# Inner layer norms: a variance that is summed and spread in one product, and a reciprocal root that is spread by DMA

### What is the reference?

```python
def _layernorm_cf(x, w, b):                      # over the 256 channels
    u = x.mean(1, keepdims=True)
    s = ((x - u) ** 2).mean(1, keepdims=True)
    xn = (x - u) / jnp.sqrt(s + EPS)
    return w[None, :, None, None] * xn + b[None, :, None, None]

src2 = _local_window_attn(src, ...)              # 14x14 windows, 4 cascaded heads, depthwise conv on q
x = _layernorm_cf(src + src2, norm1_w, norm1_b)
h = _conv1x1(x, Wfc1, bfc1)                      # 256 -> 2048
h = jax.nn.gelu(h, approximate=False)
h = _conv1x1(h, Wfc2, bfc2)                      # 2048 -> 256
return _layernorm_cf(x + h, norm2_w, norm2_b)
```

### What was edited?

For the inner norms, the sum of the squares (with EPS added) is split into a rounded and a remaining part on VectorE and goes through the same product by the matrix of 1/256 as the mean, which leaves the variance on every partition. ScalarE copies one row of it; a DMA turns that row to 4 tokens per partition; GpSimd takes the power; one DMA stores the result to DRAM and another reads it back to all 128 partitions; VectorE multiplies by that tile from SBUF. The one-column products, the diagonals and the spreading products of these norms go. The places of the projection and of the norms' products in a tile's blocks are set anew, with the order on VectorE, and the last tile's second norm works in `y`. The two direct norms keep their products.

```diff
-PROJ_AT = FC2_LAG
-N2_AT, N1_AT = (5, 8, 11), (6, 9, 12)
-SQ2_AT, SQ1_AT = 7, 8
+PROJ_AT = 1, 0
+N1_AT, SQ1_AT = ((5, 8), (3, 6)), (6, 4)
+N2_AT, SQ2_AT = (4, 7), 5
...
+            def turn_variance(p, which):
+                w, T = which - 1, tokens(p)
+                await_(a_var[w], rows_before(p, which) + 1)
+                sp.dma_start(vcol[w][0:T // 4, :], rstd[w][0:1, 0:T].rearrange("o (q j) -> o q j", j=4)).then_inc(s_var[w], 16)
+
+            def store_rstd(p, which):
+                w, T = which - 1, tokens(p)
+                await_((g_p1, g_p2)[w], p + 1)
+                sp.dma_start(rstd_d[w, 0:T].rearrange("(q j) -> q j", j=4), rcol[w][0:T // 4, :]).then_inc(s_row[w], 16)
+
+            def spread_rstd(p, which):
+                w, T = which - 1, tokens(p)
+                await_(s_row[w], 16 * (rows_before(p, which) + 1))
+                sp.dma_start(rstd[w][:, 0:T], rstd_d[w:w + 1, 0:T].broadcast_to([P, T])).then_inc(s_rstd[w], 16)
...
+                norms = [(c + 1, 1)] * (c + 1 < NTILES) + [(c - 1, 2)] * (1 <= c < NTILES)
+                for p, which in norms:
+                    turn_variance(p, which)
+                    store_rstd(p, which)
+                    spread_rstd(p, which)
...
-                    else:
-                        pe.matmul(out[:, 0:T], mean_w[:, :], tsum_hi[which - 1][:, 0:T], start=True, stop=False)
-                        mm = pe.matmul(out[:, 0:T], mean_w[:, :], tsum_lo[which - 1][:, 0:T], start=False, stop=True)
-                elif step == 1:
+                elif step == 1 and direct(p, which):
                     for j in range(4):
                         mm = pe.matmul(out[0:q, j:j + 1], tsum[which - 1][:, q * j:q * j + q], mean_f[:, 0:1], start=True, stop=True)
                 elif direct(p, which):
                     mm = pe.matmul(out[:, 0:T], mean_w[0:q, :].bitcast(F32), rdiag_f[0:q, 0:T], start=True, stop=True)
-                else:
-                    for n in range(2):
-                        mm = pe.matmul(out[:, 0:T], mean_w[0:q, :], rdiag[which - 1][n][0:q, 0:T], start=n == 0, stop=n == 1)
+                if not direct(p, which):
+                    pe.matmul(out[:, 0:T], mean_w[:, :], tsum_hi[which - 1][:, 0:T], start=True, stop=False)
+                    mm = pe.matmul(out[:, 0:T], mean_w[:, :], tsum_lo[which - 1][:, 0:T], start=False, stop=True)
                 mm.then_inc(done, 1)
...
-                    if p + 1 < NTILES and f == PROJ_AT:
+                    if p + 1 < NTILES and f == PROJ_AT[p > 0]:
                         proj(p + 1, 0, 1)
...
+            def copy_variance(p, which):
+                w, T = which - 1, tokens(p)
+                act.wait_ge((p_l1, p_l2)[w], stats_before(p, which) + 2)
+                act.activation(rstd[w][0:1, 0:T], stats_bank(p, which)[0:1, 0:T], ACT.Copy).then_inc(a_var[w], 1)
...
                     elif step == 4:
                         dve.wait_ge(sqs, p + 1)
-                        ins = dve.tensor_tensor(ts, s3[:, 0, :], s3[:, 1, :], ALU.add)
+                        if direct(p, which):
+                            ins = dve.tensor_tensor(ts, s3[:, 0, :], s3[:, 1, :], ALU.add)
+                        else:
+
+                            ins = dve.scalar_tensor_tensor(ts, s3[:, 0, :], EPS * KT, s3[:, 1, :], ALU.add, ALU.add)
...
             for p in range(NTILES + 1):
                 ln1, ln2 = p + 1 < NTILES, p >= 1
+                if p == 0:
+                    proj_split(1, 0, 1)
                 if ln1:
-                    proj_split(p + 1, 0, 1)
+                    add_proj(p + 1, 0, 1)
+                    norm(p + 1, 1, 0, 1, 2)
                 if ln2:
                     read_sums(p - 1)
                     norm(p - 1, 2, 0, 1, 2)
-                if ln1:
-                    add_proj(p + 1, 0, 1)
-                    norm(p + 1, 1, 0, 1, 2)
-                for parts in ((3,), (4,), (5,), (6, 7), (8,), (9, 10)):
+                for parts in ((3,), (4, 5, 6)):
+                    if ln1:
+                        norm(p + 1, 1, *parts)
                     if ln2:
                         norm(p - 1, 2, *parts)
-                    if ln1:
-                        norm(p + 1, 1, *parts)
+                if p + 2 < NTILES:
+                    proj_split(p + 2, 0, 1)
                 if ln1:
-                    norm(p + 1, 1, 11, 12)
+                    norm(p + 1, 1, 8, 9, 10, 11, 12)
+                if ln2:
+                    norm(p - 1, 2, 8, 9, 10)
...
                 pool.tensor_tensor(rcol[w][0:q, :], vcol[w][0:q, :], minus_half[0:q, :], ALU.pow).then_inc(done, 1)
-                if direct(p, which):
-                    return
-                pool.wait_ge(done, p0 + 1)
-                pool.tensor_tensor(rcol_hi[w][0:q, :], rcol[w][0:q, :], ones[0:q, :], ALU.mult).then_inc(done, 1)
-                pool.wait_ge(done, p0 + 2)
-                pool.tensor_tensor(rcol_lo[w][0:q, :], rcol[w][0:q, :], rcol_hi[w][0:q, :].bitcast(F32), ALU.subtract).then_inc(done, 1)
```

More of the change, by code:

```diff
@@ L104 @@
            LN0 + 7: (6,), LN0 + 8: (8, 9), LN0 + 9: (10,), LN0 + 10: (11, 12)}
-PARTS_STEPS = (0, 1, 2, 7)
+PARTS_STEPS = (0, 1, 2)
 def direct(p, which):
@@ L118, in norm_steps @@
 def norm_steps(p, which):
-    return [n for n in range(13 if which == 1 else 11) if not (direct(p, which) and n in PARTS_STEPS)]
+    return [n for n in range(13 if which == 1 else 11) if n != 7 and not (direct(p, which) and n in PARTS_STEPS)]
 def steps_before(p, which, n=0):
@@ L126, in steps_before, with stats_before, rows_before @@
     return done + (0 if which == 1 else 2) + sum(1 for m in norm_steps(p, which) if m < n)
-def powers_before(p, which):
-    return sum(1 if direct(q, which) else 3 for q in range(p))
+def stats_before(p, which):
+    return sum(3 if direct(q, which) else 2 for q in range(p))
+def rows_before(p, which):
+    return sum(not direct(q, which) for q in range(p))
 FC2_LAG = 3
 HRING = FC2_LAG + 2
-PROJ_AT = FC2_LAG
-N2_AT, N1_AT = (5, 8, 11), (6, 9, 12)
-SQ2_AT, SQ1_AT = 7, 8
+PROJ_AT = 1, 0
+N1_AT, SQ1_AT = ((5, 8), (3, 6)), (6, 4)
+N2_AT, SQ2_AT = (4, 7), 5
 class Turn:
@@ L242, with build @@
 TM = max(tokens(j) for j in range(NTILES))
-def build(nc, xa, relu_d, xrs, wqkv, bias, w1t, w2t, wpt, vec, ident_in, outs):
+def build(nc, xa, relu_d, rstd_d, xrs, wqkv, bias, w1t, w2t, wpt, vec, ident_in, outs):
     ctx = ExitStack()
@@ L265, in build @@
         ident = eye[0:HALF, 0:HALF]
-        small = sb("small", [P, 12])
+        small = sb("small", [P, 8])
         mean_f = small[:, 0:1]
@@ L269, in build @@
         mean_w = sb("mean_w", [P, P], F32R)
-        ones, minus_half = small[:, 4:8], small[:, 8:12]
+        minus_half = small[:, 4:8]
         x_in = [sb(f"x_in{g}", [P, GROUP, N]) for g in range(GROUPS)]
@@ L323, in build @@
         vcol, rcol = both("vcol", [P, 4]), both("rcol", [P, 4])
-        rcol_hi, rcol_lo = both("rcol_hi", [P, 4], F32R), both("rcol_lo", [P, 4], F32R)
-        rdiag = [[sb(f"rdiag_{n}{w}", [P, TM], F32R) for n in ("hi", "lo")] for w in (1, 2)]
+        rstd = both("rstd", [P, TM])
         bank = [ctx.enter_context(nc.psum_tensor(f"bank{b}", [P, 512], F32)) for b in range(8)]
@@ L368, in build @@
         g_p1, g_p2 = sem("norm1_rsqrt"), sem("norm2_rsqrt")
+        a_var, s_var, s_row, s_rstd = ([sem(f"{n}{w}") for w in (1, 2)] for n in ("variance_row", "variance_turned", "rstd_row", "rstd_spread"))
         def col(name, j=0):
@@ L387, in tap_in_psum, with last_r @@
             return padded(QROW * (k // 5) + k % 5)
+        def last_r(p):
+            return y if p == NTILES - 1 else r
         def proj_bank(p, c):
@@ L447, in store_last_tile @@
                         await_(v_l2, steps_before(NTILES - 1, 2, 11))
-                    sp.dma_start(outs[k][p - FIRST[k]][:, half * T:(half + 1) * T], r[:, half * T:(half + 1) * T]).then_inc(s_out, 16)
+                    sp.dma_start(outs[k][p - FIRST[k]][:, half * T:(half + 1) * T], y[:, half * T:(half + 1) * T]).then_inc(s_out, 16)
+            def turn_variance(p, which):
[10 more added lines that the diff above has]
+                sp.dma_start(rstd[w][:, 0:T], rstd_d[w:w + 1, 0:T].broadcast_to([P, T])).then_inc(s_rstd[w], 16)
             def load_proj(j):
@@ L487, in stack_q @@
                 else:
-                    await_(s_set, 8)
+                    await_(s_set, 7)
                 for n, (row, part) in enumerate(((0, q_hi), (2, q_hi), (1, q_lo))):
@@ L686, in stats @@
                 else:
-                    pe.wait_ge(steps, steps_before(p, which, (3, 5, 8)[step]))
+                    pe.wait_ge(steps, steps_before(p, which, ((3, 5, 8) if direct(p, which) else (3, 7))[step]))
                 if step == 0:
                     if p == 0 and which == 1:
-                        pe.wait_ge(s_set, 6)
+                        pe.wait_ge(s_set, 5)
                     if which == 1 and p == 1:
@@ L699, in stats @@
                         for kk in range(KT):
```

(84 more changed lines are left out.)

9 lines of the change are left out of this document (4 added, 5 removed).

### What does the profiler show before the change?

The page is one execution under the profiler, slowest core; times in us unless marked ns, Lnnn a source line. Parts: engine busy times, 40 slices in busy tenths (PEclk is TensorE's granted clock), DMA queues, the critical chain, the costliest instruction groups (busy, mean ns, idle before and its releaser), DMA issues.

```text
span 529.1 us, 8979 instructions; the slowest of 8 cores (522.8 to 529.1 us)
## 1 busy us (share of the span) xinstructions
PE 480.7 (91%) x2872; PEld 415.9 (79%) x2872; DVE 317.9 (60%) x857; ACT 299.4 (57%) x627; POOL 290.1 (55%) x356
## 2 busy tenths in 40 slices
PE   4488989888889799999999999999999999999993
PEld 3377878777778778998888888888888888888891
DVE  7879999999999455174246436453744474243433
ACT  3478888889999465544534353435442543534540
POOL 5878888887555203553465455546454644464450
PEclk9779999999999799999999999999999999999997
DMA  8533444544323323011002100210110020001010
GB/s 189 173 110 81 122 122 124 124 122 104 90 56 88 85 58 98 2 39 40 1 2 69 40 0 1 78 40 0 40 40 22 2 61 1 0 1 40 2 40 22
DMA packets 33420, 30.85 MB, mean 58 GB/s; under 512 B 5499, under 2 KB 27643, under 8 KB 33373
## 3 DMA queue, kind: packets, MB, share of 16 engines
q1 hardware_dynamic: 33373, 30.27, 21.7%
HBM read 16.15 MB, written 6.89 MB: 44 GB/s over the span
## 4 chain that ended last, share of the span: by engine, by line
PE 72%; DVE 16%; issue 4%; ACT 3%; DMA 3%; POOL 1%; SPq 1%; DVEq 0%; POOLq 0%; ACTq 0%
PE bank L735 26%; PE bank L748 26%; DVE conv L981 6%; PE bank L674 4%; PE bank L643 4%; DVE nscore L1023 3%; PE bank L575 3%; PE bank L613 2%; PE bank L626 2%; PE bank L706 2%; ACT prob L852 1%; DVE room L1008 1%; PE bank L711 1%; DVE x_in L1047 1%; PE bank L600 1%
## 5 line engine op out<-in xcount | busy, mean ns | idle before, releaser
L1268 POOL TENSOR_TENSOR room<-x_in,h_hi 128x504 fp32r<-128x504 f32 (+2 forms) x112 | 140.0, 1250 | 157.0 <-ACT x_in L906 81.9
L903 ACT ACTIVATE h_hi<-bank,vecs 128x504 fp32r<-128x504 f32 (+2 forms) x112 | 72.0, 643 | 170.8 <-PE bank L735 170.8
L748 PE MATMUL bank<-h_hi,w2h 128*128 128x504 f32 (+2 forms) x224 | 82.9, 370 | 0.1
L748 PE MATMUL bank<-room,w2h 128*128 128x504 f32 (+2 forms) x224 | 82.9, 370 | 0.0
L748 PE MATMUL bank<-h_hi,w2l 128*128 128x504 f32 (+2 forms) x224 | 82.8, 370 | 0.0
L906 ACT ACTIVATE x_in<-bank,vecs 128x504 f32<-128x504 f32 (+2 forms) x112 | 71.1, 635 | 0.0
L643 PE MATMUL bank<-vt,probt 98*98 98x98 f32 x576 | 63.8, 255 | 0.0
L852 ACT ACTIVATE prob<-nscore,nmax 98x196 f32<-98x196 f32 x144 | 57.8, 452 | 4.0 <-DVE nmax L1023 3.0
L735 PE MATMUL bank<-room,w1h 128*128 128x504 f32 x192 | 59.9, 393 | 0.0
L643 PEld LDWEIGHTS bank<-vt,probt 98*98 98x98 f32 x576 | 57.6, 172 | 0.0
L613 PE MATMUL bank<-room 128*98 128x392 f32 x72 | 31.9, 443 | 25.7 <-DVE nmax L1023 19.6
(11 more groups left out here) (133 smaller groups left out, 899.8 us busy)
## 6 DMA issues: line engine op xcount, KB each, us to landing
x_in<-in_xa SPq DMA_DIRECT2D x12, 294.0 KB, 4.4
room<-room SPq DMA_DIRECT2D x24, 147.0 KB, 2.6
room<-room SPq DMA_DIRECT2D x36, 98.0 KB, 2.0
relu_d<-relu SPq DMA_DIRECT2D x18, 147.0 KB, 3.0
proj_in<-relu_d SPq DMA_DIRECT2D x9, 168.0 KB, 2.8
y<-in_xr SPq DMA_DIRECT2D x9, 168.0 KB, 2.9
out<-r SPq DMA_DIRECT2D x9, 168.0 KB, 2.4
y<-in_xr SPq DMA_DIRECT2D x6, 196.0 KB, 3.1
```

What stands on the lines that cost most here:

```text
L748: mm = pe.matmul(acc[c][:, 0:T], w[:, f, c * P:(c + 1) * P], x[:, (p * FB + f) % HRING, 0:T], start=f == 0 and n == 0, stop=f == FB - 1 an ...
L903: act.activation(h_hi[:, b % HRING, 0:T], hid[f % 2][:, 0:T], ACT.Gelu, bias=col("b1", f)).then_inc(a_g, 1)
L1268: pool.tensor_tensor(h_lo[:, b % HRING, 0:T], h_f[b % 3][:, 0:T], h_hi[:, b % HRING, 0:T].bitcast(F32), ALU.subtract).then_inc(g_hl, 1)
```

### How fast was the old version?

| what | value |
|---|---|
| time, median of 3 runs | 529.98 us |
| the profiled execution's own time | 530.91 us |
| its span on the slowest core | 529.1 us |
| spans of the 8 cores | 522.8 to 529.1 us |
| PE busy | 480.7 us (91%) |
| DVE busy | 317.9 us (60%) |
| ACT busy | 299.4 us (57%) |
| POOL busy | 290.1 us (55%) |
| chain that ended last | PE 72%, DVE 16%, issue 4%, ACT 3%, DMA 3% |

### Faster or slower?

Change in run time: +1.8%.

The changed kernel takes 539.44 us (median of 4 runs, 537.67 to 540.0) against 531.21 us for the kernel before beside it (4 runs, 528.94 to 572.02); the ratio is 1.0177, with a 95% interval of 1.0142 to 1.0212. I had forecast 521 us.

What follows compares the result with a forecast made beforehand. TensorE was taken as the limit, other engines counting only if a wait reaches it. From the time before, 9.5 us and about 0.5 us came off and about 1 us went back: 521 us, 8 times in 10 between 517.5 and 525.

Steps and rivals of the forecast that it cites:

- TensorE is the limit, and each inner norm gives back 0.79 us, 9.5 us in all: In the 12 inner norms, the four one-column products go and the last pair is replaced by an equal one, saving TensorE 9.5 us.
- The small corrections: On TensorE beside the main saving: about 0.5 us more off for a waiting product, about 1 us back for a projection.
- the 1 us for the second tile's projection: Second tile: the projection moves up to where its split operand is barely ready, adding back about 1 us.
- The 0.5 us taken off for a product's wait: Inner norms: a product now waits on VectorE; about 0.5 us more was taken off the time.
- At 2.0 to 2.9 us a transfer some 9 us: Inner norms: copy, transfer, power (1.02 us), store and spreading load take some 9 us, off TensorE.
- a little over 1 us of slack: First tile, the tightest place: spread row lands near 229 us, leaving a little over 1 us before TensorE would wait.
- Later tiles have more slack: Tiles after the first: the norm's chain has more room than the first tile's little over 1 us.
- The named way to no gain: First norms: queued small transfers take about twice as long, TensorE waits 1.5 to 2 us in six tiles; 531 us; within 1%: 0.13.

### Why was the prediction wrong?

Main cause: the reciprocal root goes to a DRAM row in 126 pieces of 16 bytes, and the load that spreads it over the partitions reads that row right behind; so it lands in 4.3 to 6.7 us (medians by core), where I had counted at most 2.9, and what stands behind it comes late too. Four runs show it; in each only the row that is read, or how it is stored, was changed, so that the norms multiply by other numbers at the same cost. With the load taken from 128 rows of an input it landed in 2.7 to 4.7 us and the kernel took 522.74 us; from one input row read 128 times, 3.1 to 4.1 us and 522.18 us; from the same tensor, but the row written a tile earlier, 3.3 to 3.7 us and 524.87 us; from the row just written, but stored in one piece of 2016 bytes, 3.1 to 4.4 us and 519.84 us. The change as it stands took 539.44. The store in pieces adds to it: from its issue to the load's it took 1.4 to 4.4 us, and 1.2 to 1.3 in one piece. On the two cores where that was slowest (medians of 3.2 and 3.7 us) the load's median was 4.6 us, and they ended as late (533.0 and 533.9 us) as two with a quick store (1.5 us) and a load of 6.5 and 6.7 us (533.2 and 532.4).

- **TensorE is the limit, and each inner norm gives back 0.79 us, 9.5 us in all: right.** With the copy, transfers and power left out, a tile with two inner norms took 48.42 us against 50.14, the tiles' stage 9.3 us less, and the kernel 522.53 us (0.9851 of the time before), near the 521 that I had forecast. The price of the products was right; the loss lies in what took their place.
- **The small corrections:** the 1 us for the second tile's projection was too much. In the trace after its first product stands about 0.3 us later than the spacing of the products ahead of it gives. The 0.5 us taken off for a product's wait no run prices by itself.
- **"At 2.0 to 2.9 us a transfer some 9 us": this is the step that failed.** That priced the whole chain from the variance to the spread row from loads of data that had lain in DRAM, and moves of long runs. In the first tile the turn (at most 2.6 us, from issue to the power's start) and the store (2.6) fit; in later tiles and on other cores the store took up to 4.4. The spreading load did not fit: 4.3 us in the first tile, 6.6 in the median on the slowest core. In the first tile the chain took 11.3 us, and what follows on VectorE 6.2 where the kernel before needed 5.0, so TensorE waited 2.56 us where I saw a little over 1 us of slack.
- **"Later tiles have more slack": wrong by what it left out.** For the path that I meant it held: a tile's first operand came late only once. But I followed one chain. From the second tile on two norms are in work, and SyncE issues the second norm's turn behind the first norm's spreading load: in the second tile the turn is issued at 263.82 us and the power that waits for it starts at 269.96, 6.1 us for 1.5 KB. GpSimd takes its work in order, so the waiting power held back the differences that fc2 needs (7.1 us of TensorE's waits). SyncE too works in order: the second norm's late end put off the output's store, that the next residual, that VectorE's addition, and that the reading of fc2's sums (6.7 us). Issuing both turns first took GpSimd's wait for the turn from 33.1 to 0.7 us and the kernel to 530.25 us with the load still slow, so a little over half of the loss went this way: 1.0177 to 0.9991, of 1.0177 to about 0.985. There the second norm's store stood behind the load in place of its turn (7.6 us from its issue to its load's, in the second tile).
- **The named way to no gain** was slow small transfers that close each first norm's chain too late, with a wait of 1.5 to 2 us in six tiles, at 531 us. That late transfers would reach TensorE was right, where they would was not: it waited for a tile's first operand in one tile only (2.6 us), and 13.8 us within fc2, by way of the second norm and the residual. The slowest transfer was the large one.

The waits are not all. The tiles' stage of the changed kernel, then that of the run without copy, transfers and power (window, length, PE busy us and products, clock, DMA share, GB/s):

```profile
195.21:525.01 329.80, 312.36 (x1464) 0.99 0.24 34
```

```profile
200.08:507.64 307.56, 306.70 (x1464) 1.00 0.11 28
```

Of the 22.2 us between them TensorE stands idle for 16.6 more, and the same 1464 products take 5.7 us longer. A part of that is the clock. After the 4.20 us in which TensorE stood still the granted clock fell to the lower of its two levels (1.2 of 2.4 GHz) for most of 3.7 us; the first three stages below are the end of that wait and what follows it, the last what follows a wait of 1.92 us that ended at 433.55:

```profile
399.00:403.30 4.30, 0.13 (x1) 1.00 0.00 0
403.30:407.00 3.70, 3.67 (x10) 0.58 0.02 4
407.00:411.00 4.00, 4.00 (x18) 0.96 0.00 0
434.00:438.00 4.00, 4.00 (x13) 0.57 0.93 29
```

Ten products in 3.7 us, where 18 fit into the next 4.0: about 1.5 us more than the wait itself (3.7 less 10 x 4.0/18). By the same count the second fall, 13 products in 4.0 us, costs about 1.1. The other 3 us of the 5.7 stay open.

What stays open: why memory answers slowly for a row just written in small pieces; no trace here looks inside it. Also how the loss divides between the slow load and the slow store, as no run made the store quick and left the load slow; and why it strikes some cores and not others. In the four runs of the changed kernel the cores ended between 513.7 and 538.2 us, and without the transfers between 511.4 and 521.4: some cores lost little or nothing, and the time is that of the slowest. In one of the four the cores of one die ended at 535.6 to 537.9 us and those of the other at 514.2 to 520.4; no trace shows their transfers. Where later tiles read the row of the tile before, the first tile's load, still of a row just written, took 4.8 to 7.4 us on one die and 3.3 to 3.8 on the other. The Trainium skill, DMA: Bandwidth & Descriptors, section Specifications, says that transfers under 512 B are done by reading, changing and writing back. By that rule a 16-byte piece is the costly kind of write; the traces agree in so far as the store in such pieces took 1.4 to 4.4 us and the store in one piece 1.2 to 1.3, but no run shows the mechanism, or that it slows the read. Whether a fresh row in pieces is also slow when read once, by one partition, was not tried.

The Trainium skill, same page, section Two DMAs through the same engine are not ordered, says that within one queue of one DMA engine descriptors start in order. The trace agrees in so far as the turn needed at most 2.6 us to the power's start with nothing ahead of it and 6.1 us behind the load.

### What carries over to other kernels?

Price a round trip through DRAM by how its row is written as well as by its bytes: here storing the row in one piece was worth nearly 20 us (519.84 against 539.44), so store in long pieces where you can, and look at the landing time of the read right behind. When a cheap step on the limiting engine is traded for a chain of transfers, follow everything that stands behind each transfer in order, on the issuing queue and on the engine that waits; here the second norm and the residual stood there, and TensorE paid for those. A small transfer should be issued ahead of a large one that is not needed sooner: that order alone took 539.44 us to 530.25.

### What did the runs show that I had not expected?

- The spreading load of a fresh row moved little while it kept the DMA engines busy. A stage of the changed kernel around the first norm's load in the second tile (window, length, then busy us and instructions of PE, PEld, DVE, ACT and POOL, clock, DMA share, GB/s):

```profile
263.00:271.00 8.00, 8.00 (x37) 6.60 (x36) 1.17 (x1) 3.75 (x6) 1.63 (x2) 1.00 0.52 32
```

  That is a DMA share of 0.52 at 32 GB/s; before, the stretch from 340 to 380 us moved 14 GB/s at 0.05.
- Reading one input row 128 times is hardly slower than reading 128 rows: medians of 3.1 to 4.1 us by core against 2.7 to 4.7.
- The cores part ways: in the profiled execution the same program ended between 526.5 and 537.4 us on the eight cores, while with the store in one piece they lie between 513.9 and 518.2.
- GpSimd's late work also reached VectorE. While GpSimd made four held-back differences in a row in the second tile (271.87 to 276.81 us), one scaling on VectorE took 6.02 us, against a median of 0.54. It does not explain the loss: the run with the store in one piece shows the same, at 6.06 us, and is the fastest of all.
